# Attention scores of two heads issued together in separate row tiles, in a two-layer transformer kernel

## What was changed

Scores of an even head and the next odd head are issued together, their four products interleaved. Each contracts only over the partitions that hold the head: 64 in L1 (so that q needs no zeros and is copied out of PSUM at once), and a block of 32 in L0. In L0 the block holds four heads, so q is masked still, but 4 masked copies serve 16 heads; successive heads lie in different blocks, and the rows of Wo and bv and the order of v follow this order. GpSimd builds the mask of the four copies by two small additions at the start. Scores now have 4 PSUM banks and the ring 2. The probabilities before turning have 4 buffers in place of 3. The masked copies come at two places in the order instead of eight, and the filling of q1's zeros goes away.

```diff
-RING, SCORE_BANKS, PROB_BUFS, TURNED_BUFS, AHEAD, H_BUFS = 3, 3, 3, 6, 3, 4
+RING, SCORE_BANKS, PROB_BUFS, TURNED_BUFS, AHEAD, H_BUFS = 2, 4, 4, 6, 3, 4
...
-        by_head = sb("by_head", [P, H0, S])
+        q0_masked = sb("q0_masked", [P, PER, S])
...
-        q1 = sb("q1", [P, 2, C1, S])
+        q1 = sb("q1", [P, C1, S])
...
             def score_operands(n):
                 layer, h = turn.units[n]
-                return {"L0x": lambda: (q0xT[:, :], k0xT[:, :]), "L0": lambda: (by_head[:, h, :], k0T[:, :]),
-                        "L1": lambda: (q1[:, h % 2, h // 2, :], k1T[:, h // 2, :])}[layer]()
+                slot, half = (slice(h % m * P // m, (h % m + 1) * P // m) for m in (PER, P // HD1))
+                return {"L0x": lambda: (q0xT[:, :], k0xT[:, :]), "L0": lambda: (q0_masked[slot, h // PER, :], k0T[slot, :]),
+                        "L1": lambda: (q1[half, h // 2, :], k1T[half, h // 2, :])}[layer]()
...
-                    def by_head_part(j):
-                        if j == 0:
-                            pool.wait_ge(*was_read("q0"))
-                        for h in range(j * HEADS_AT_ONCE, (j + 1) * HEADS_AT_ONCE):
-                            nc.gpsimd.tensor_scalar(by_head[:, h, :], q0T[:], head_mask[:, h:h + 1], None, ALU.mult).then_inc(masked, 1)
+                    def masked_q_part(g):
+                        if g == 0:
+                            pool.wait_ge(made, 9)
+                            pool.wait_ge(*was_read("q0"))
+                        nc.gpsimd.tensor_scalar(q0_masked[:, g, :], q0T[:], slot_mask[:, g:g + 1], None, ALU.mult).then_inc(masked, 1)
...
                     def q1_part(j):
                         of = arrived("q1", j).rearrange("p (c s) -> p c s", c=2)
-                        nc.scalar.activation(q1[0:HD1, 0, 2 * j:2 * j + 2, :], of[0:HD1], ACT.Copy, scale=SCALE1)
-                        copy_out(q1[HD1:P, 1, 2 * j:2 * j + 2, :], of[HD1:P], scale=SCALE1)
+                        copy_out(q1[:, 2 * j:2 * j + 2, :], of, scale=SCALE1)
...
                     def scores(n):
                         layer, h = turn.units[n]
+                        if layer != "L0x" and h % 2:
+                            return
...
-                            pe.wait_ge(masked, h + 1)
+                            pe.wait_ge(masked, h // PER + 1)
...
-                        if n >= SCORE_BANKS:
-                            pe.wait_ge(probs_ready, T * (n - SCORE_BANKS + 1))
-                        q, k = score_operands(n)
-                        for t in range(T):
-                            ins = nc.tensor.matmul(score_bank[n % SCORE_BANKS][:, t, :], q[:, t * P:(t + 1) * P], k, start=True, stop=True)
-                        ins.then_inc(scores_ready, 1)
+                        pair = [n] if layer == "L0x" else [n, n + 1]
+                        if pair[-1] >= SCORE_BANKS:
+                            pe.wait_ge(probs_ready, T * (pair[-1] - SCORE_BANKS + 1))
+                        for t in range(T):
+                            for m in pair:
+                                q, k = score_operands(m)
+                                ins = nc.tensor.matmul(score_bank[m % SCORE_BANKS][:, t, :], q[:, t * P:(t + 1) * P], k, start=True, stop=True)
+                                if t == T - 1:
+                                    ins.then_inc(scores_ready, 1)
```

More of the change, by code:

```diff
@@ L53 @@
 HEADS_PER_BANK = {"L0x": 1, "L0": PER, "L1": P // HD1}
-HEADS_AT_ONCE = 2
-RING, SCORE_BANKS, PROB_BUFS, TURNED_BUFS, AHEAD, H_BUFS = 3, 3, 3, 6, 3, 4
+RING, SCORE_BANKS, PROB_BUFS, TURNED_BUFS, AHEAD, H_BUFS = 2, 4, 4, 6, 3, 4
 SOFT, ELEM = "scalar", "vector"
@@ L89, in full_turn @@
         11: ["q0", "k0"],
[L90 to L95, removed]
+        12: ["v0", ("masked_q", 0), ("masked_q", 1)],
+        13: [("masked_q", 2), ("masked_q", 3)],
         18: ["o1", "moments_xf"],
-        19: ["normal_xf", ("by_head", 6)],
-        20: ["xfT", ("by_head", 7)],
+        19: ["normal_xf"],
+        20: ["xfT"],
         21: ["gate1", "x3b", "x1b"],
@@ L108, in full_turn @@
         turn += behind.get(k, [])
-    turn += ["o0", "w1T", ("f", 0), "moments_ln1", ("f", 1), "finish_ln1", "fill_q1", ("f", 2), "x1T", "wb1", "gate0", ("h", 0),
+    turn += ["o0", "w1T", ("f", 0), "moments_ln1", ("f", 1), "finish_ln1", ("f", 2), "x1T", "wb1", "gate0", ("h", 0),
              ("h", 1), "pick0", ("h", 2), ("h", 3)]
@@ L134, in __init__ @@
                     self.stages.append((name, self.units.index(units[i])))
-            elif name in ("fill", "fill_q1"):
+            elif name == "fill":
                 if not last:
@@ L177, in encoder_kernel @@
         head_mask = sb("head_mask", [P, H0])
+        half_mask, slot_mask = sb("half_mask", [P, H0 // 2]), sb("slot_mask", [P, PER])
         expert_no = sb("expert_no", [P, E])
@@ L284, in encoder_kernel @@
             rows = slice(j * SLOT, j * SLOT + HD0)
-            layer0.append((wo0[rows, :, :], d["L0_ffn_Wo"].rearrange("(g j d) n -> j d g n", j=PER, d=HD0)[j]))
-            layer0.append((bv0[rows, :], d["L0_ffn_bv"].rearrange("(g j d) -> j d g", j=PER, d=HD0)[j]))
+            layer0.append((wo0[rows, :, :], d["L0_ffn_Wo"].rearrange("(j g d) n -> j d g n", j=PER, d=HD0)[j]))
+            layer0.append((bv0[rows, :], d["L0_ffn_bv"].rearrange("(j g d) -> j d g", j=PER, d=HD0)[j]))
         layer0 += [(row[n][:], d["L0_ffn_" + n].partition_broadcast(P)) for n in ("ln1_g", "ln1_b", "ln2_g", "ln2_b")]
@@ L327, in make_constants @@
                            allow_small_or_imprecise_dtypes=True).then_inc(made, 1)
+            pool.wait_ge(made, 7)
+            nc.gpsimd.tensor_tensor(half_mask[:], head_mask[:, 0:8], head_mask[:, 8:16], ALU.add).then_inc(made, 1)
+            pool.wait_ge(made, 8)
+            nc.gpsimd.tensor_tensor(slot_mask[:], half_mask[:, 0:4], half_mask[:, 4:8], ALU.add).then_inc(made, 1)
         def fill_zeros(_):
@@ L336, in fill_zeros @@
             nc.gpsimd.memset(v0[:], 0.0).then_inc(zeroed, 1)
-        def fill_q1(_):
-            nc.vector.memset(q1[F1:P, 0, :, :], 0.0)
-            nc.vector.memset(q1[0:F1, 1, :, :], 0.0).then_inc(zeroed, 1)
         def emit_turn(turn, first_seq, last_seq, next_seq):
@@ L378, in value_operands @@
                 return {"L0x": lambda: (v0x[:, k, :], slice(0, P)),
-                        "L0": lambda: (v0[:, k, h, :], slice(h % PER * SLOT, (h % PER + 1) * SLOT)),
+                        "L0": lambda: (v0[:, k, h % PER * G0 + h // PER, :], slice(h % PER * SLOT, (h % PER + 1) * SLOT)),
                         "L1": lambda: (v1[:, k, h * HD1:(h + 1) * HD1], slice(h % 2 * HD1, (h % 2 + 1) * HD1))}[layer]()
@@ L444, in x3b_part @@
                         add_row(x3b, x3, "bs2", x3b_ready)
-                    def by_head_part(j):
-                        if j == 0:
+                    def masked_q_part(g):
+                        if g == 0:
+                            pool.wait_ge(made, 9)
                             pool.wait_ge(*was_read("q0"))
-                        for h in range(j * HEADS_AT_ONCE, (j + 1) * HEADS_AT_ONCE):
-                            nc.gpsimd.tensor_scalar(by_head[:, h, :], q0T[:], head_mask[:, h:h + 1], None, ALU.mult).then_inc(masked, 1)
+                        nc.gpsimd.tensor_scalar(q0_masked[:, g, :], q0T[:], slot_mask[:, g:g + 1], None, ALU.mult).then_inc(masked, 1)
                     run({**{"moments_" + n: lambda _, n=n: rstd_of(n) for n in NORMS},
-                         "fill": fill_zeros, "xb": xb_part, "x1b": x1b_part, "srcb": srcb_part, "x2b": x2b_part, "x3b": x3b_part, "by_head": by_head_part})
+                         "fill": fill_zeros, "xb": xb_part, "x1b": x1b_part, "srcb": srcb_part, "x2b": x2b_part, "x3b": x3b_part, "masked_q": masked_q_part})
                 @block.scalar
@@ L771, in _ @@
                          **{"normal_" + n: lambda _, n=n: normalize(n) for n in NORMS if n not in ("ln1", "ln2")},
-                         "fill_q1": fill_q1, "moments_x": moments_x, "moments_ctx": moments_ctx, "moments_m1": moments_m1,
+                         "moments_x": moments_x, "moments_ctx": moments_ctx, "moments_m1": moments_m1,
                          "moments_xa": moments_xa,
```

## What the kernel has to compute

```python
x = x + L0_xattn(_layernorm(x), ctx)   # cross-attention, 1 head of width 128
x = x + L0_ffn(_layernorm(x))          # self-attention, 16 heads of width 8; then 8 experts, top 2, hidden 256
x = x + L1_xattn(_layernorm(x), ctx)   # cross-attention, 16 heads of width 64
x = x + L1_ffn(_layernorm(x))          # 8 experts, top 2, hidden 64, and one shared expert

# each attention, with its own q, k, v projections:
scores = einsum('bqhd,bkhd->bhqk', q, k) * scale
probs  = softmax(scores, axis=-1)
out    = einsum('bhqk,bkhd->bqhd', probs, v)
```

## Where the time went without the edit

| engine | busy us | share of the span |
|---|---|---|
| TensorE, matmuls (PE) | 888.0 | 90% |
| TensorE, weight loads (PEld) | 683.3 | 69% |
| VectorE (DVE) | 671.4 | 68% |
| ScalarE (ACT) | 584.8 | 59% |
| GpSimd (POOL) | 215.7 | 22% |

### One profiled run, no edit

The page is one execution under the profiler, slowest core; times in us unless marked ns, Lnnn a source line. Parts: engine busy times, 40 slices in busy tenths (PEclk is TensorE's granted clock), DMA queues, the critical chain, the costliest instruction groups (busy, mean ns, idle before and its releaser), DMA issues. The chain is left out here.

```text
span 989.4 us, 17049 instructions
## 1 busy us (share of the span) xinstructions
PE 888.0 (90%) x5440; PEld 683.3 (69%) x5440; DVE 671.4 (68%) x2194; ACT 584.8 (59%) x1728; POOL 215.7 (22%) x313
## 2 busy tenths in 40 slices
PE   4879999898998799997998979989999899999895
PEld 2657777776767577685776857767677777768664
DVE  3565788458795577855777658765788468785564
ACT  1454777436674466645767467663777538674661
POOL 2700152010520205102160013400152011510100
PEclk9999999999999989998999999999999899999998
DMA  3600000000000000000000000000000000000000
GB/s 79 166 1 1 11 1 1 1 7 9 0 0 0 7 9 0 0 0 16 0 0 0 6 10 0 0 0 6 10 0 0 0 6 1 1 2 1 7 1 6
DMA packets 18297, 9.07 MB, mean 9 GB/s; under 512 B 8688, under 2 KB 17408, under 8 KB 18240
## 3 DMA queue, kind: packets, MB, share of 16 engines
q1 hardware_dynamic: 18240, 8.46, 3.4%
HBM read 7.41 MB, written 1.05 MB: 9 GB/s over the span
## 5 line engine op out<-in xcount | busy, mean ns | idle before, releaser
L468 ACT ACTIVATE probs<-scores,neg_max 128x256 f32<-128x256 f32 x528 | 245.4, 475 | 44.1 <-DVE neg_max L615 43.5
L476 ACT ACTIVATE probsT<-turned 128x512 f32<-128x512 f32 x264 | 157.9, 598 | 103.5 <-PE turned L852 101.5
L615 DVE TENSOR_REDUCE neg_max<-scores 128x2 f32<-128x512 f32 x264 | 180.6, 684 | 49.9 <-PE scores L843 49.8
L623 DVE TENSOR_SCALAR probs<-probs,inv 128x256 f32<-128x256 f32 x528 | 183.4, 389 | 9.5
L852 PE MATMUL turned<-ident,probs 128*128 128x128 f32 x1056 | 166.0, 281 | 17.7 <-DVE probs L623 9.4
L852 PEld LDWEIGHTS turned<-ident,probs 128*128 128x128 f32 x1056 | 123.7, 143 | 72.1 <-issue 42.4
L843 PE MATMUL scores<-k1T,q 128*128 128x256 f32 x512 | 140.3, 398 | 7.1 <-ACT probs L468 5.8
L843 PE MATMUL scores<-k0T,by_head 128*128 128x256 f32 x512 | 137.0, 392 | 0.6 <-ACT v L462 0.6
L450 POOL TENSOR_SCALAR by_head<-q0T,head_mask 128x256 f32<-128x256 f32 x128 | 121.8, 968 | 28.2 <-DVE q0T L708 28.2
L843 PEld LDWEIGHTS scores<-k1T,q 128*128 128x128 f32 x512 | 93.6, 197 | 31.0 <-issue 10.1
L468 ACT ACTIVATION_READ_ACCUMULATOR probs<-scores,neg_max 128x1 f32 x528 | 108.7, 206 | 0.0
(11 more groups left out here) (170 smaller groups left out, 1071.9 us busy)
## 6 DMA issues: line engine op xcount, KB each, us to landing
x<-in_x SPq DMA_DIRECT2D x8, 128.0 KB, 2.2
w<-in_L_ffn_W SPq DMA_DIRECT2D x1, 1024.0 KB
out<-acc SPq DMA_DIRECT2D x8, 128.0 KB, 1.8
ctxt<-in_ctx SPq DMA_DIRECT2D x8, 96.0 KB, 2.0
wq<-in_L_xattn_Wq SPq DMA_DIRECT2D x1, 512.0 KB, 9.4
wo<-in_L_xattn_Wo SPq DMA_DIRECT2D x1, 512.0 KB, 9.4
wk<-in_L_xattn_Wk SPq DMA_DIRECT2D x1, 384.0 KB, 7.2
wv<-in_L_xattn_Wv SPq DMA_DIRECT2D x1, 384.0 KB, 8.5
```

Source lines behind the costliest of these rows:

```text
L468: nc.scalar.activation(probs[:, n % PROB_BUFS, t, :], score_bank[n % SCORE_BANKS][:, t, :], ACT.Exp, bias=neg_max[:, n % 4, t:t + 1], scal ...
L476: nc.scalar.activation(probsT[:, n % TURNED_BUFS], turn_bank[:], ACT.Copy).then_inc(turned_copied, 1)
L615: nc.vector.tensor_reduce(neg_max[:, n % 4, :], score_bank[n % SCORE_BANKS][:], axis=AXIS_X, op=ALU.max, negate=True).then_inc(max_ready, 1)
L623: ins = nc.vector.tensor_scalar(probs[:, n % PROB_BUFS, t, :], probs[:, n % PROB_BUFS, t, :], inv[:, n % 4, t:t + 1], None, ALU.mult)
```

## Expected

TensorE was taken to bound the kernel where the change acts. Attention's 9 us gain per sequence, less 2 to 3 us for the short ring, nets 6 to 7 us over 8 sequences, 48 to 56 us: 936 us, range 905 to 970.

## Timing with the edit

Change in run time: +12.7%.

The changed kernel takes 1119.89 us (median of 4 runs, 1108.31 to 1128.62), against 990.73 us for the kernel before, run beside it. The ratio is 1.127, with a 95% interval of 1.121 to 1.134: slower by some 129 us. The profiled execution, with a span of 1126.9 us, is the longest of the four.

A forecast was written before the change was run, and what follows sets the result against it.

The forecast's parts named there:

- the forecast gain: Whole kernel: net 6 to 7 us for each of 8 sequences, 48 to 56 us in all.
- Row tiles overlap: Attention scores: two heads' scores run at once on separate row tiles, as column tiles were seen to do.
- The clock: named as a small risk: TensorE, now often idle, might be granted a lower clock; called a smaller risk, with no size or separate chance.
- The ring of 2 banks: Among the experts: TensorE waits for bank readers, estimated to cost 2 to 3 us per sequence.
- some tenths of a us at many jobs: Experts: TensorE's wait per job, readers of 0.84 and 1.26 us against one covering job of some 1.05 us.
- The gain of 9 us per turn among the heads, with VectorE as the new limit: Attention: about 77 us per sequence falls to about 68; VectorE, needing about 16 of every 20 us, becomes the limit.
- Fewer masked copies on GpSimd, one copy of q1 on ScalarE: Attention: fewer masked copies and one q1 copy in place of two help a little; no size given.
- The strongest way to the other side, row tiles that don't overlap, with 1020 us: Attention scores: each pair still pays four full products, plus tiling changes and shorter ring; near 1020 us, no separate chance.
- The sign: Whole kernel: faster by over 0.5% at chance 0.86, within 0.5% at 0.05, slower by over 0.5% at 0.09.

## Afterwards

### Why the prediction was wrong

The change came out 13% slower (1119.9 us) where 936 us, 5% faster, was forecast. Two costs make up nearly all of it. In L0's heads TensorE was granted half its clock for 17 to 27 us of each turn, where the scores were contracted over 32 partitions; with 64 partitions the kernel took 1046.6 us. And the ring of 2 banks made TensorE wait among the experts; that alone took the kernel before from 989.3 to 1046.8 us. With both undone the kernel took 993.1 us, so the forecast gain was missing as well. Point by point:

- **Row tiles overlap: right.** The scores of a pair, 8 records, take 1.06 to 1.13 us, as much as one head's 4 records had. The Trainium skill, in "TensorEngine Tiling (Array Packing)", Key Properties, has it that different tiles load weights and multiply in parallel; this trace agrees. Scores went from 277.3 to 175.4 us of busy time.
- **The clock: named as a small risk, put at nothing in the sum, and it was over half of the loss.** This is the main cause, with the ring beside it. In L0's heads the granted clock fell to 0.50 (1.2 GHz), and every product there took about twice its time: four heads 11.71 us in place of 6.80 us. With the scores contracted over 64 partitions, and with that eight masked copies in another order in place of four, the clock was 1.00 in the same part of a turn, L0's stretch took 40.6 us in place of 51.2 us, and the kernel 1046.6 us in place of 1119.9 us. The prediction tied the risk to TensorE being idle. That fits where the clock fell: TensorE had been busy for only 2.26 of the 4.50 us before, and for 3.58 us at the same place of the kernel before, where it didn't fall. It doesn't fit how long it stayed low. In both kernels the same list of products followed the fall, 6.67 and 6.50 us of work in 6.80 us; with 64 partitions the clock then came back, with 32 it stayed at 0.50 for 27.3 us. Nor do the waits for the copy of the turned probabilities set it, which were the same at both clocks (7 of them, 5.4 us). The Trainium skill, in "TensorE: Matmul & The Clock Gate", Part 1, says that the clock follows how busy TensorE has been recently. By this trace that fits the fall, though the same idle stretch brought none in three turns with 64 partitions, and it doesn't fit the return; here the measurement decides. Why the height of the tile matters stays open, and it isn't all: with the pair's scores moved behind a turning, at 32 partitions still, the clock was low for 10 to 14 us of a turn, and with only the ring of 3 given back for 14 to 24 us.
- **The ring of 2 banks: the mechanism was right, the size wrong.** 2 to 3 us per turn were forecast; the experts' stretch grew from 37.9 to 46.5 us. With nothing but the buffer counts changed, the kernel before took 1046.8 us, 57.5 us more than the 989.3 us beside it; giving the banks back to the changed kernel took off 70.7 us. The term that was mis-sized is the wait of "some tenths of a us at many jobs", reckoned with one job of some 1.05 us between a bank's uses. The job between is at times much shorter (the turning of the gate weights, 0.38 us, against a reader of 0.84 us), the other reader with its 1.25 us is longer than any job, and such waits come one after another, so an expert's step went from 3.02 to 4.69 us.
- **The gain of 9 us per turn among the heads, with VectorE as the new limit: wrong, and this keeps the kernel from gaining once the two costs are gone.** With 64 partitions and a ring of 3 the kernel took 993.1 us, ratio 1.0058 (1.0033 to 1.0082) to the kernel before, and the heads of a turn took 82.2 us against 81.4 us. The sum took the work off TensorE and asked for the next engine by busy share. But in the old order a head's scores stood between the turnings of two heads and hid the 0.6 us copy of the single bank of turned probabilities. Issued with its neighbour's, they no longer did: the pair has 3.30 us of TensorE's work, but also 0.77 us of waiting, 4.07 us against 3.92 us before. The Trainium skill, in "TensorEngine Tiling (Array Packing)", PSUM Bottleneck, warns that tiling quickens TensorE and not the evacuation of PSUM; the trace agrees, though it is the order around one bank, and not a slower copy, that costs here. With the orders of TensorE and ScalarE both moved, at 64 partitions and a ring of 2, a pair in a plain run of L0's heads took 3.24 us and L0's stretch 38.1 us, less than the 39.2 us before the change. The kernel came down by only 8.1 us, to 1038.5 us: in L1's heads, among the projections, TensorE then waited for VectorE's division, and the experts, at a lower clock in several turns, took 10 us more.
- **Fewer masked copies on GpSimd, one copy of q1 on ScalarE: no gain to be seen.** GpSimd's busy time fell from 215.7 to 124.8 us, and VectorE's division from 389 to 366 ns, in a kernel that TensorE's clock and waits made slower.
- **The strongest way to the other side, row tiles that don't overlap, with 1020 us: not what happened.** The sign came by other ways.

The two costs share 17 us (73.3 and 70.7 us alone, 126.8 us together). They overlap in L0's heads: in the profiled executions the 64 partitions took 71 us off them with a ring of 2 and 43 us with a ring of 3.

### What to carry to other kernels

Work taken off the busiest engine is a gain only if it wasn't also covering a wait: look at what stands between two uses of a single buffer before moving it, and follow the loop through all engines, since each has its own order. Count a shorter ring job by job, each reader against the one job that remains to cover it, not by an average job. When packing small contractions, look at the granted clock of that stretch in the first trace; if it halves, try a taller tile early, and look both at what TensorE waited for ahead of the fall and at what it runs until the clock is back.

### What the runs showed of the hardware

- Scores contracted over 32 partitions, two tiles at once, between full-size turnings: granted clock 0.50 for 27.3 us on end, with TensorE busy for 23.60 us of it. The same place with 64 partitions: 1.00, or 0.50 for 3.4 to 6.8 us. With all 128 partitions, in the kernel before: 1.00 in every turn from the second on.
- One fall of each of the two kernels came behind 4.50 us in which TensorE was busy for 2.26 us; the same stretch was without a fall in some turns of the kernel with 64 partitions. In the kernel before it was busy for 3.58 us of 4.50 there, and there was no fall.
- Two row tiles of 64 or 32 partitions overlap as two or four column tiles do: 8 records of two row tiles in 1.13 us, 8 of two column tiles in 1.08 us, 16 of four column tiles in 1.07 us, and 4 records at full width in 1.03 us.
